# Masks as a constant sum, query chunks in later gather stages, rows scattered into the result

**Trace summary.** One profiled execution on the slowest core, in us unless ns is written; L12 is line 12 of the kernel. 1 busy time (PEld: TensorE's weight loads), 2 busy tenths in 40 slices (PEclk: granted clock), 3 DMA queues, 4 the chain that ended last, 5 costly groups with the idle time before them and its releaser, 6 DMA issues. The chain is left out here.

```text
span 2309.7 us, 36972 instructions
## 1 busy us (share of the span) xinstructions
PE 1542.2 (67%) x9264; PEld 1128.1 (49%) x9265; DVE 1442.5 (62%) x3456; ACT 564.7 (24%) x1359; POOL 1030.6 (45%) x1062
## 2 busy tenths in 40 slices
PE   4617888852898878874287775054876714739996
PEld 3415555532545656553276664043765503626664
DVE  8868999962324766765257776353777746535654
ACT  1104555641432101003240000045000005702222
POOL 1013000004762545542467777545777772653332
PEclk9756777776999988986699998577989855569998
DMA  2019444122331323221234443313444435423334
GB/s 64 0 46 292 137 137 137 58 61 95 103 98 50 90 72 91 88 75 30 94 110 129 128 130 112 84 62 106 122 130 132 121 103 169 156 78 63 62 62 101
DMA packets 123784, 229.69 MB, mean 99 GB/s; under 512 B 25054, under 2 KB 76571, under 8 KB 123368
## 3 DMA queue, kind: packets, MB, share of 16 engines
q0 software_dynamic: 55296, 136.81, 22.4%
q1 hardware_dynamic: 67928, 89.90, 12.7%
q10 hardware_dynamic: 464, 2.00, 0.3%
HBM read 171.55 MB, written 60.27 MB: 100 GB/s over the span
## 5 line engine op out<-in xcount | busy, mean ns | idle before, releaser
L1444 POOL DMA_INDIRECT ring<-a_rows,tab x768 | 741.2, 965 | 454.0 <-DVE best L1505 228.1
L1505 DVE TENSOR_TENSOR best<-best,ring 128x256 f32 x792 | 337.7, 426 | 349.7 <-DMA ring<-a_rows,tab 161.1
L1366 PE MATMUL bank<-part,pick 128*128 128x256 bf16 x3000 | 367.0, 288 | 112.9 <-DVE pick L1477 111.8
L1366 PEld LDWEIGHTS bank<-part,pick 128*128 128x128 bf16 x3000 | 306.2, 103 | 173.9 <-DVE pick L1477 68.7
L962 POOL DMA_INDIRECT a_rows<-a_st,rowid x75 | 72.1, 962 | 390.5 <-DVE a_st L955 371.6
L1366 PE MATMUL bank<-part,shared_room 128*128 128x256 bf16 x1500 | 185.9, 289 | 57.9 <-DVE hot_max L1484 57.9
L1484 DVE TENSOR_REDUCE hot_max<-bank 128x256 f32<-128x2048 f32 x75 | 171.4, 2286 | 62.6 <-PE bank L1366 62.6
L1366 PEld LDWEIGHTS bank<-part,shared_room 128*128 128x128 bf16 x1500 | 154.4, 104 | 95.5 <-issue 68.2
L1597 ACT ACTIVATE agg_t<-bank 128x256 f32 (+1 forms) x75 | 27.9, 383 | 683.8 <-PE bank L1586 681.9
L981 PE MATMUL bank<-w_ab,xs 128*128 128x256 f32 x300 | 76.2, 414 | 142.2 <-ACT xs L1569 97.5
L739 ACT ACTIVATE far<-iota,gq 125x128 f16<-125x128 f16 x400 | 120.8, 387 | 196.4 <-DVE gq L825 196.4
(11 more groups left out here) (406 smaller groups left out, 2492.6 us busy)
## 6 DMA issues: line engine op xcount, KB each, us to landing
xb_dram<-pad_row SPq DMA_DIRECT2D x20, 1300.0 KB, 11.5
wanted<-hot_dram SPq DMA_DIRECT2D x75, 256.0 KB, 3.6
lo_bc<-lo_dram SPq DMA_DIRECT2D x20, 625.0 KB, 4.8
ring<-a_rows,tab POOLq DMA_INDIRECT x768, 2.8
w<-in_L_ffn_W SPq DMA_DIRECT2D x16, 512.0 KB
row<-xb_dram SPq DMA_DIRECT2D x56, 130.0 KB, 2.1
xin<-x_perm POOLq DMA_DIRECT2D x1, 3212.5 KB, 16.4
xin<-in_x SPq DMA_DIRECT2D x1, 3072.0 KB
```

The source lines that it names most:

```text
L1366: mm = pe.matmul(banks[:, c0:c0 + D], pick1[p][:, u, k % KH * P:(k % KH + 1) * P], parts[i][:, u, :], start=u == blocks[0] and i == 0, sto ...
L1444: pool.indirect_dma_start(ring[s % K][:], None, a_rows[l], bass.IndirectOffsetOnAxis(ap=tab[:, s:s + 1].bitcast(U32), axis=0)).then_inc(la ...
L1505: dve.tensor_tensor(m, m, ring[k][:], ALU.max).then_inc(used, 1)
```

**Old kernel.**

| what | value |
|---|---|
| time, median of 3 runs | 2311.4 us |
| the profiled execution: its time, its span | 2311.41 us, 2309.7 us |
| busy TensorE (matmul) / VectorE / ScalarE / GpSimd | 67% / 62% / 24% / 45% |
| first and last mask of equal pairs (L808) | 173.7 us, 452.7 us |
| first hot tile's reduction in layer 0, last in layer 2 (L1484) | 725.7 us, 1861.8 us |
| last scatter with an add issued by GpSimd (L2096) | 2293.69 us, 1.56 us long |
| the two copies of `acc` to the result issued (L2083, L2160) | 2297.47 us and 2297.48 us; 9.6 and 11.8 us to landing |

**Reference program.**

```python
# x: 3125 x 256, src and dst: 50000 edges
xn = layernorm(x)
# three layers of message passing (l = 0, 1, 2)
h = xn
for l in range(3):
    e = relu((h[dst] - h[src]) @ thetas[l].T + h[src] @ phis[l].T)
    agg = segment_max(e, src, num_segments=3125)      # empty segments: 0
    h = relu(batchnorm(agg) * gammas[l] + betas[l])
# linear attention over all nodes, 8 heads of 32
q, k = elu(xn @ wq + bq) + 1, elu(xn @ wk + bk) + 1
v = xn @ wv + bv
mix = (q @ (k.T @ v)) / (q @ sum(k) + 1e-6)           # per head
x = x + h + (mix @ wo + bo)
# 8 experts of width 512, two of them for each row
xf = layernorm(x) * gamma + beta
w = softmax of the top 2 of (xf @ Wr + br)
y = sum over e of w[:, e] * (gelu(xf @ W1[e] + b1[e]) @ W2[e] + b2[e])
out = x + y
```

**Patch.** Masks: instead of multiplying by the triangle, TensorE first adds a constant matrix (0 for an earlier edge, -1 for any other) to the bank by a matmul with the identity, over 4 blocks at once; ScalarE then takes Relu of the sum. VectorE's mask is gone; ScalarE's order in a chunk mixes the 5 masks of the chunk after next with the distances and one-hots of the next chunk. Queries: the 8 query chunks leave layer 0's stage; layers 1 and 2 do four each, in steps spaced by three, with two hot tiles to a chunk. Layer 0 now alternates two halves of PSUM for its hot tiles, layers 1 and 2 use one half. Result: `acc` is gone; residual sums and expert rows are scattered straight into `out`, rows beyond it are dropped by a bound, and the final copy goes.

```diff
                     def pairs(cc, i, qd):
+                        pe.matmul(ps[qd % 2][0:EB, 0:4 * EB], ident_h[:],
+                                  not_earlier[:].unsqueeze(1).broadcast_to([EB, 4, EB]), start=True, stop=False,
+                                  skip_group_check=True)
                         for b in range(4):
                             one = lot[i][:, 4 * qd + b, :]
                             mm = pe.matmul(ps[qd % 2][0:EB, b * EB:(b + 1) * EB], one, one,
-                                           start=True, stop=True, skip_group_check=True)
+                                           start=False, stop=b == 3, skip_group_check=True)
...
                 def _(act):
+                        def mask(cc, qd):
+                            act.wait_ge(eq_ready, cc * QD + qd + 1)
+                            act.activation(eqm[qd % 2][:], ps[qd % 2][0:EB, 0:4 * EB].rearrange("p (a b) -> p a b", a=4),
+                                           ACT.Relu).then_inc(eq_masked, 1)
...
                         def step(c, i, fronts, loads):
+                            if fronts:
+                                mask(cc + 2, 0)
+                            if not last:
+                                distance(cc + 1, 1 - i, 0)
+                            if fronts:
+                                mask(cc + 2, 1)
+                            if not last:
+                                one_hots(cc + 1, 1 - i, 0)
...
                 def _(dve):
-                        def mask(cc, qd):
-                            dve.wait_ge(eq_ready, cc * QD + qd + 1)
-                            dve.tensor_tensor(eqm[qd % 2][:], ps[qd % 2][0:EB, 0:4 * EB]
-                                              .rearrange("p (a b) -> p a b", a=4),
-                                              earlier[:].unsqueeze(1).broadcast_to([EB, 4, EB]),
-                                              ALU.mult).then_inc(eq_masked, 1)
...
+        NQ = NP // QC // (LAYERS - 1)
...
         def after_step(l):
             plan = [[] for _ in range(FIXED - HS)]
             first = 11 if l == 0 else 3
             plan[first] += [("pick", 0), ("pick", 1)]
-            at = first + 1
-            if l == 0:
+            at, n = first + 1, 0
+            if l:
                 for c in range(NQ):
-                    plan[at] += [("hot", 3 * c), ("divide", c)]
-                    plan[at + 1] += [("hot", 3 * c + 1)]
-                    plan[at + 1 + c % 2] += [("hot", 3 * c + 2)]
-                    at += 2 + c % 2
-            for n in range(3 * NQ if l == 0 else 0, NT):
-                plan[min(at, FIXED - HS - 1)] += [("hot", n)]
-                at += 1
+                    plan[at] += [("hot", 2 * c), ("divide", c)]
+                    plan[at + 1] += [("hot", 2 * c + 1)]
+                    at, n = at + 3, n + 2
+            free = FIXED - HS - at
+            for i in range(NT - n):
+                plan[at + i * free // (NT - n)] += [("hot", n + i)]
             return plan
...
-                    def hot_tile(n, p, again):
-                        b = 1 if l == 0 else p
+                    def hot_tile(n, p, again, half=1):
+                        b = half
                         pe.wait_ge(picked_made, n + 1)
                         if again:
-                            pe.wait_ge(hot_best, n if l == 0 else n - 1)
+                            pe.wait_ge(hot_best, n if l else n - 1)
...
                     if l == 0:
-                        attention.keys(pe)
+                        keys.tensor(pe)
                         pe.wait_ge(low_made, 1)
+                        for i in range(6):
+                            hot_tile(i, i % 3, i > 1, i % 2)
+                        with pe.Fori(1, NT // 6) as j:
+                            for i in range(6):
+                                hot_tile(6 * j + i, i % 3, True, i % 2)
+                        hot_tile(NT - 1, 0, True, 0)
+                    else:
+                        pe.wait_ge(low_made, 1)
                         def chunk(c, again):
-                            attention.query(pe, c, again)
-                            hot_tile(3 * c, 0, again)
-                            attention.sums(pe, c, again)
-                            hot_tile(3 * c + 1, 1, True)
-                            attention.mix(pe, c)
-                            hot_tile(3 * c + 2, 2, True)
+                            queries.query(pe, c, again)
+                            hot_tile(2 * c, 0, again)
+                            queries.sums(pe, c, again)
+                            hot_tile(2 * c + 1, 1, True)
+                            queries.mix(pe, c)
...
             pool.indirect_dma_start(
-                acc, bass.IndirectOffsetOnAxis(ap=nodeid[0:r, n:n + 1].bitcast(U32), axis=0),
+                out, bass.IndirectOffsetOnAxis(ap=nodeid[0:r, n:n + 1].bitcast(U32), axis=0),
                 xin[0:r, n, 0:D], None).then_inc(added[n % 2], 16)
...
-                    sp.dma_start(out[0:HALF, :], acc[0:HALF, :]).then_inc(out_stored, 16)
-                    sp.wait_ge(out_stored, 32)
...
                         pool.indirect_dma_start(
-                            acc, bass.IndirectOffsetOnAxis(ap=yid[k][:].bitcast(U32), axis=0), yo[k][:], None,
-                            compute_op=ALU.add).then_inc(added[k], 16)
+                            out, bass.IndirectOffsetOnAxis(ap=yid[k][:].bitcast(U32), axis=0), yo[k][:], None,
+                            bounds_check=N - 1, oob_is_err=False, compute_op=ALU.add).then_inc(added[k], 16)
...
-                    act.dma_start(out[HALF:N, :], acc[HALF:N, :]).then_inc(out_stored, 16)
```

More of the change, by code:

```diff
@@ L104, in build @@
         xb_dram = dram("xb_dram", ((EXPERTS * NT + 1) * P, XROW))
-        acc = dram("acc", (N + 2 * P, D))
         a_rows = [dram(f"a_rows{l}", (ROWS, D)) for l in range(LAYERS)]
@@ L546, in build @@
             xw = [sb3(f"xw{i}", [P, CB, 2, NT], F16) for i in range(2)]
-            earlier = sb3("earlier", [EB, EB], F16)
+            not_earlier = sb3("not_earlier", [EB, EB], F16)
+            ident_h = sb3("ident_h", [EB, EB], F16)
             eqm = [sb3(f"eqm{i}", [EB, 4, EB], F16) for i in range(2)]
@@ L581, in build @@
             assert some * PADS == EXPERTS * NT and some % 2 == 0
-            made2, dve2 = sem("made2"), sem("dve2")
+            made2, dve2, masks_made = sem("made2"), sem("dve2"), sem("masks_made")
             lo_loaded = [sem(f"lo_loaded{i}") for i in range(2)]
@@ L607, in _ @@
                     pool.iota(gnum_i[:], [[1, 4]], base=-HC0, channel_multiplier=4).then_inc(made2, 1)
-                    pool.memset(earlier[:], 1.0).then_inc(made2, 1)
+                    pool.memset(not_earlier[:], 0.0).then_inc(made2, 1)
                     pool.wait_ge(made2, 2)
-                    pool.affine_select(out=earlier[:], in_=earlier[:], compare_op=ALU.is_gt, fill=0.0, base=0,
+                    pool.affine_select(out=not_earlier[:], in_=not_earlier[:], compare_op=ALU.is_gt, fill=-1.0, base=0,
                                        pattern=[[1, EB]], channel_multiplier=-1).then_inc(made2, 1)
@@ L646, in _ @@
                         hold(sp, table_stored, w * 48 + 48)
-                    hold(sp, pads_stored, windows * (2 * 16 * PADS) + 32)
+                    hold(sp, pads_stored, windows * (2 * 16 * PADS) + 16)
                 @block.tensor
@@ L679, in _ @@
                     windows = pe.value_load(nwin[0:1, 0:1], min_val=1, max_val=NW)
+                    pe.wait_ge(masks_made, 1)
+                    pe.wait_ge(made2, 3)
                     pe.wait_ge(begun_made, 1)
@@ L727, in _ @@
                     act.dma_start(xb_dram[EXPERTS * NP:EXPERTS * NP + P, :], pad_row[:, 0, :]).then_inc(pads_stored, 16)
-                    act.dma_start(acc[N:N + 2 * P, :].rearrange("(b p) d -> p b d", b=2), pad_row[:, :, 0:D]
-                                  ).then_inc(pads_stored, 16)
                     windows = act.value_load(nwin[0:1, 0:1], min_val=1, max_val=NW)
                     with act.Fori(0, windows) as w:
+                        def mask(cc, qd):
+                            act.wait_ge(eq_ready, cc * QD + qd + 1)
+                            act.activation(eqm[qd % 2][:], ps[qd % 2][0:EB, 0:4 * EB].rearrange("p (a b) -> p a b", a=4),
+                                           ACT.Relu).then_inc(eq_masked, 1)
@@ new lines, in distance @@
+                        def distance(cc, i, hb):
+                            b0, b1 = (0, 12) if hb == 0 else (12, CB)
+                            if hb == 0:
+                                act.wait_ge(gq_ready, cc + 1)
+                            for b in range(b0, b1):
+                                ins = act.activation(far[hb][:, b - b0, :], iota[0:EB, 0:P], ACT.Abs,
+                                                     bias=gq[i][:, b, 1:2], scale=-1.0)
+                            ins.then_inc(far_ready, 1)
```

(132 more changed lines are left out.)

**Effect.** Run time went down by 2.4%.

The changed kernel took 2255.5 us (median of 8 runs, 2251.28 to 2256.28); the kernel before took 2309.5 us beside it. The ratio is 0.9763, 95% interval 0.9752 to 0.9774: 54 us faster, at half of the forecast gain. The profiled execution's span was 2253.0 us against 2309.7 us.

| stretch, by first and last events | before, us | after, us | difference |
|---|---|---|---|
| start to the first gathered row's maximum (sorting, masks, tables, keys' input) | 576.2 | 565.3 | -10.9 |
| from there to the first sum behind layer 0's gather | 493.8 | 375.1 | -118.7 |
| from there to the same sum of layer 1 | 425.2 | 469.4 | +44.2 |
| from there to the same sum of layer 2 | 425.0 | 470.8 | +45.8 |
| from there to the last scatter of an expert's rows | 373.6 | 365.5 | -8.1 |

The account below looks back on a forecast made before the run. It took VectorE to bound the masks, TensorE layer 0's gathers, and GpSimd, stopped by VectorE's divisions, layers 1 and 2. Sum: 2311 - 35 (masks) - 110 (layer 0) + 45 (chunks) - 11 (copy) = 2200 us, range 2155 to 2245.

Parts of the forecast that it names:

- Sign and main source: Whole kernel: faster, chance 0.94; the largest saving was layer 0's gather stage without the queries, about 110 us.
- Two terms of the sum: Layers 1 and 2: query chunks add 45 us; mask stage: 35 us saved over 20 chunks.
- Layer 0 would come near the pace of GpSimd's gathers and save 110 us.: Layer 0's gather stage: without queries, 160 gathers take some 215 us in place of 325, about 110 us less.
- Each chunk would cost layers 1 and 2 about 5.5 us, 45 us in all.: Layers 1 and 2, four chunks each: divisions hold VectorE some 8 us, GpSimd doesn't win back 5.5 us a chunk.
- the way to a slower kernel: Layers 1 and 2: single PSUM half serialises TensorE and VectorE, chunks cost 136 us; about 2376 us in all; slower: 0.04.
- The masks would save 35 us, at 12 to 12.5 us a chunk.: Mask stage: VectorE loses 3.4 us a chunk, ScalarE gets 3 us, about 11.3 in all; 35 us saved over 20 chunks.
- TensorE may be the next limit unless its clock rises with the load.: Mask stage: TensorE, 51.5 of 60 us busy at 0.73 of its clock, gets five more 500-column matmuls a chunk.
- The copy's end would save 11 us, and the bound, beside a VectorE-bound loop, would cost nothing.: Kernel's end: the copy of 9.6 to 11.8 us after the last scatter goes, 11 us; the scatter's bound costs nothing.

**Why the prediction missed.**

The prediction was 2200 us, 2155 to 2245; measured were 2255.5 us, 54 us less than before where 111 us were forecast. Sign and main source were right; the gain was half. Two terms of the sum missed by 69 us together (45 for the chunks, 24 for the masks); 9 us more in layer 0 than forecast and 8 us up to the experts' last scatter, which no step forecast, made up for some of it by luck. The main cause of the measured outcome: taking the eight query chunks out of layer 0's gather stage shortened that layer by 119 us, and the same chunks put into layers 1 and 2 lengthened those by 90 us. With the queries left in layer 0, the rest of the change alone took 2279.4 us, so the move is worth only 24 us (some 5 us of the difference between 119 and 90 came with the rest of the change).

*Layer 0 would come near the pace of GpSimd's gathers and save 110 us.* Right: 119 us, with 39 gathers in 50 us instead of 25. Layer 0's hot tiles (rows fetched by 60 matmuls each and reduced by VectorE) also got both halves of PSUM in place of one; what that gave by itself was not run.

*Each chunk would cost layers 1 and 2 about 5.5 us, 45 us in all.* This step failed; it is 90 us. Three terms make it up, by the times of the hot tiles' reductions. First, the 12 steps with chunks took 30 us more in each layer (149 instead of 119), 7.5 us a chunk. The mechanism was the forecast one, only larger: VectorE frees no buffer for 14 us while it reduces a hot tile and divides twice, of which I had counted the 8 us of the divisions; GpSimd fills the ring and stands 7.0 us. That the block's length is the cause was shown: with the reciprocals cut to 8 of 400 columns the stand fell to 2.1 us, a chunk from 37.4 to 32.5 us, and both layers together lost 39.5 us. The block also holds 2.29 us in which VectorE is idle, between the division and the next maximum: the trace has the load of the step's eight tile offsets into registers there, 2.8 us long. In the next step the same load runs while VectorE reduces a hot tile and is hidden. This is read from the trace; no run took the load away. Second, from the first of the 17 hot tiles behind the chunks to the end of the layer's gather it took 12 us more a layer (192 instead of 180). I had named their single half of PSUM only as the way to a slower kernel, at another price, and put nothing for it into the sum. With those tiles in two halves the kernel took 2232.0 us, 23.5 us less, which is about the whole of this term. In one half TensorE's matmuls and VectorE's reduction take turns, and a turn was 9.2 us where TensorE had its full clock and 10.8 us where it had not, beside 10.1 us a step with two halves. On that the Trainium skill, "Perfetto Trace Analysis", section Matmuls, says that independent groups of matmuls should rotate through PSUM banks so that reading one out overlaps the next; the trace agrees, as TensorE's wait for the reduction (2.48 us a tile) is gone there. Third, the first hot tile comes 2 to 3 us later in each layer; why stays open.

*The masks would save 35 us, at 12 to 12.5 us a chunk.* This step failed too: 13.1 us a chunk on average and 11 us saved, although VectorE lost 67 us of work. I took the busiest engine's total as the chunk's length. (That total, 11.3 us for ScalarE, isn't what its terms give: 34 of 60 us over a chunk of 14 us and 3 us for the masks make 10.9.) In truth the last mask stood at the end of ScalarE's list, behind distances that need VectorE's counts, and the next counts need that mask: a ring of 13.7 us through three engines, none of them more than 83% busy in the stretch from 240 to 300 us. With the masks ahead in ScalarE's list and nothing else changed the kernel took 2204.6 us, 51 us less, and a chunk 10.8 us. The Trainium skill, "Perfetto Trace Analysis", section Optimizing Scalar/DVE Operations, says: "if DVE is saturated, offloading some work to Scalar (or even GPSIMD) may make sense". VectorE was saturated here (57.6 of 60 us); the offload alone gave 11 us and the place in the receiving engine's list 51 us more.

*TensorE may be the next limit unless its clock rises with the load.* It rose: the granted clock in the stretch from 240 to 300 us went from 0.73 to 1.00, and busy time fell from 51.5 to 49.7 of 60 us with more matmuls. The kernel with the queries left in layer 0, whose mask stage is the same, had 0.88 there and the same 13.7 us a chunk; so the clock was not the limit, and what sets it was not isolated.

*The copy's end would save 11 us, and the bound, beside a VectorE-bound loop, would cost nothing.* The saving was right: 9.1 us at the end. The loop was not VectorE-bound, though: in the kernel before, TensorE was busy 198 of 200 us there and VectorE 120.

```profile
2080.00:2280.00 200.00, 197.74 (x840) 133.22 (x839) 119.88 (x423) 57.10 (x94) 72.09 (x47) 1.00 0.40 62
```

The expert loop even got 7 us shorter, which wasn't forecast. It comes with the masks or the scatter and not with the queries, as the kernel with the queries left in layer 0 has it too; which of its instructions is the cause stays open.

**What to carry to other kernels.**

Work taken off a full engine is worth what its new place in the other engine's list allows: before counting totals, follow the ring from the moved result to whatever it feeds and back to what stands ahead of it in the list. Where a paced stream runs beside in-order work, price an insertion by the unbroken time in which no buffer comes free, not by its share of busy time. Here blocks of 14.1 and 9.2 us left GpSimd standing 7.0 and 2.1 us, so the ring covered 7.1 us, and GpSimd stood for what was longer. And a stage that gives work away frees its buffers, while the stage that takes it pays in buffers too: the layers that took the chunks gave up a half of PSUM, and getting it back for the tiles behind the chunks was worth 12 us or more in each.

**What the runs showed of the hardware.**

TensorE's granted clock in the mask stage (240 to 300 us) was 0.73, a mix of its two levels of 1.2 and 2.4 GHz, and with five 500-column matmuls a chunk added it was 1.00 in one kernel and 0.88 in another. The mean of the 512-column matmuls of the stage went from 482 ns in the kernel before to 388 ns in the changed one, so TensorE did more in less busy time. In the changed layers 1 and 2 the 60 matmuls of a hot tile took 6.7 us at a granted clock of 1.00 and 8.2 us at 0.81, with the same wait of 2.48 us ahead of both. VectorE's reciprocal took 2.65 us for 400 fp32 columns and 0.20 us for 8, where other operations on 400 columns took 0.56 us. Loading eight values from SBUF into VectorE's registers took 2.8 us; VectorE stood idle for 2.29 us of it behind a division, and for none of it during a reduction.
